# Four sums instead of two for the scattered results of a mixture of experts

## What was changed

There are four sums, and result buffer j always goes to sum j. A send no longer waits for another send's landing; the wait that lets a result buffer be written again is as before. The dense stage fills three sums with zeros instead of one. The join loads four sums for each part, and VectorE adds them in two steps, with 2048 and 1024 elements per partition.

```diff
-SUMS = 2
+SUMS = 4
...
                 if turn.front:
-                    sp.dma_start(sum_b[bass.ds(c * CHUNK, CHUNK), :].rearrange("(t p) d -> p t d", p=P),
-                                 padrow[:, 0:D].unsqueeze(1).to_broadcast([P, TT, D])).then_inc(zero_out, 16)
+                    for s in (sum_b, sum_c, sum_d):
+                        sp.dma_start(s[bass.ds(c * CHUNK, CHUNK), :].rearrange("(t p) d -> p t d", p=P),
+                                     padrow[:, 0:D].unsqueeze(1).to_broadcast([P, TT, D])).then_inc(zero_out, 16)
                 if turn.kind == "first":
-                    sp.dma_start(sum_a[TOKENS:TOKENS + P, :], padrow[:, 0:D]).then_inc(zero_out, 16)
+                    for s in (sum_a, sum_c, sum_d):
+                        sp.dma_start(s[TOKENS:TOKENS + P, :], padrow[:, 0:D]).then_inc(zero_out, 16)
...
             for i in range(JOIN):
                 dve.wait_ge(part_in[i], 16 * SUMS)
+                V.tensor_tensor(part[:, 0:2, i, :], part[:, 0:2, i, :], part[:, 2:4, i, :], ALU.add).then_inc(folded, 1)
+                dve.wait_ge(folded, i + 1)
                 V.tensor_tensor(part[:, 0, i, :], part[:, 0, i, :], part[:, 1, i, :], ALU.add).then_inc(summed, 1)
...
             def send(g, at, j):
-                free = tile_done(sent, g, j, SUMS)
-                apart(pool, tile_done(put_set, g, j), tile_done(y_done, g, j), *([(free[0], free[1] * 16)] if free else []))
+                apart(pool, tile_done(put_set, g, j), tile_done(y_done, g, j))
                 G.indirect_dma_start(out=sums[j % SUMS],
...
-            pool.wait_ge(zero_out, 16 * (CHUNKS + 1))
+            pool.wait_ge(zero_out, 16 * 3 * (CHUNKS + 1))
```

More of the change, by code:

```diff
@@ L141, in build @@
     listed = nc.dram_tensor("listed", (LISTED, XW), F32, kind="Internal").ap()
-    sum_a, sum_b = sums = [nc.dram_tensor(f"sum_{n}", (TOKENS + P, D), F32, kind="Internal").ap() for n in "ab"]
+    sum_a, sum_b, sum_c, sum_d = sums = [nc.dram_tensor(f"sum_{n}", (TOKENS + P, D), F32, kind="Internal").ap() for n in "abcd"]
     ctx = ExitStack()
@@ L321, in build @@
         put_set = [sem(f"put_set{j}") for j in range(GROUP)]
+        folded = sem("folded")
         summed = sem("summed")
```

## What the kernel has to compute

```python
def _L0_ffn_ref(hidden_states, gate_w, expert_gate_up, expert_down, ...):
    x = hidden_states.reshape(-1, H)
    routing_probs = softmax(x @ gate_w.T)
    topk_w, topk_idx = top_k(routing_probs, K)             # K = 4 of E = 16
    topk_w = topk_w / topk_w.sum(axis=-1, keepdims=True)
    combine = (one_hot(topk_idx, E) * topk_w[..., None]).sum(1)
    shared = _silu_mul(x @ shared_gate_up.T, SI) @ shared_down.T
    shared = shared * sigmoid(x @ shared_gate_vec.T)

    def step(acc, ew):
        w_gu, w_d, cw = ew
        h = _silu_mul(x @ w_gu.T, I)                       # I = 176
        return (acc + h @ w_d.T * cw[:, None], None)
    sparse, _ = scan(step, zeros_like(x), (expert_gate_up, expert_down, combine.T))
    return shared + sparse

x = x + _L0_attn_ref(_layernorm(x), ...)                   # x: 2 x 2048 x 256, f32
x = x + _L0_ffn_ref(_layernorm(x), ...)
```

## Where the time went without the edit

| what | value |
|---|---|
| time, median of three runs | 1127.63 us |
| profiled execution: time, span | 1135.92 us, 1133.1 us |
| TensorE (PE) busy, share of the span | 941.4 us, 83% |
| GpSimd (POOL) busy | 608.6 us, 54% |
| VectorE (DVE) busy | 679.0 us, 60% |
| mean granted TensorE clock | 0.93 |
| sends to sum_a, to sum_b | 72 of 1552 ns, 72 of 1551 ns on GpSimd |
| chain that ended last: transfers into sum_a, into sum_b | 11%, 8% of the span |
| loads of the join from sum_a, sum_b: issue to landing | 12.1 us, 13.6 us, 512 KB each, 8 of each |

### One profiled run, no edit

One profiled execution on the slowest core, in us unless ns is written; L12 is line 12 of the kernel. 1 busy time (PEld: TensorE's weight loads), 2 busy tenths in 40 slices (PEclk: granted clock), 3 DMA queues, 4 the chain that ended last, 5 costly groups with the idle time before them and its releaser, 6 DMA issues.

```text
span 1133.1 us, 20588 instructions
## 1 busy us (share of the span) xinstructions
PE 941.4 (83%) x5544; PEld 814.8 (72%) x5545; DVE 679.0 (60%) x1614; ACT 483.6 (43%) x1023; POOL 608.6 (54%) x479
## 2 busy tenths in 40 slices
PE   3189989989989989989989978189999999999930
PEld 3078878877877876876877756179888888888830
DVE  4765965956957847848848738645444444444423
ACT  3445435335325326327327205345545555554520
POOL 4043348448357447457367374536666666666640
PEclk9599989989989989989989979689999999999975
DMA  7200102102102111111110152947677666666659
GB/s 297 75 1 19 35 9 80 56 10 75 53 21 81 37 36 66 37 47 55 37 56 28 38 199 92 301 102 119 115 118 118 115 116 117 121 115 112 104 114 375
DMA packets 73296, 104.80 MB, mean 92 GB/s; under 512 B 8336, under 2 KB 61712, under 8 KB 72752
## 3 DMA queue, kind: packets, MB, share of 16 engines
q0 software_dynamic: 26928, 37.90, 18.7%
q1 hardware_dynamic: 45184, 62.31, 17.5%
q10 hardware_dynamic: 1152, 4.19, 0.9%
HBM read 49.05 MB, written 55.31 MB: 92 GB/s over the span
## 4 chain that ended last, share of the span: by engine, by line
issue 31%; POOL 25%; DMA 23%; PE 10%; DVE 5%; ACT 2%; SPq 2%; POOLq 1%; DVEq 0%; ACTq 0%
DMA sum_a<-ysb,put_now 11%; POOL hid_lo L1286 9%; PE ring L468 9%; DMA sum_b<-ysb,put_now 8%; POOL listed L1341 8%; POOL res L1334 4%; DMA part<-sum_b 2%; POOL sum_a L1349 2%; POOL sum_b L1349 2%; DMA eraw<-w_down 1%; PE scr L468 1%; DMA wraw<-w 1%; DVE wlo L1011 1%; SPq L457 1%; POOL sc L1321 1%
## 5 line engine op out<-in xcount | busy, mean ns | idle before, releaser
L1286 POOL TENSOR_TENSOR hid_lo<-hid,hid_hi 128x512 fp32r<-128x512 f32 x112 | 160.2, 1438 | 205.5 <-ACT hid_hi L710 205.1
L1228 DVE SCALAR_TENSOR_TENSOR eh<-eg,xg,ring 128x176 f32<-128x176 f32 x144 | 57.2, 397 | 170.9 <-ACT eg L842 164.1
L1349 POOL DMA_INDIRECT sum_a<-ysb,put_now x72 | 111.7, 1552 | 87.4 <-DMA sum_a<-ysb,put_now 44.5
L468 PE MATMUL ring<-y_hi,whi 128*128 128x512 f32 x256 | 109.0, 426 | 50.5 <-DVE hid L934 25.8
L1341 POOL DMA_INDIRECT listed<-xrow,slot_u x128 | 128.9, 1007 | 37.1 <-issue 37.1
L1349 POOL DMA_INDIRECT sum_b<-ysb,put_now x72 | 111.7, 1551 | 56.8 <-DMA sum_b<-ysb,put_now 29.9
L468 PE MATMUL ring<-feat_hi,whi 128*128 128x512 f32 x288 | 117.5, 408 | 17.5 <-DVE hid L934 14.9
L468 PE MATMUL ring<-whi,hid_hi 128*128 128x256 f32 x448 | 127.8, 285 | 1.4 <-POOL hid_lo L1286 1.4
L468 PE MATMUL ring<-wlo,hid_hi 128*128 128x256 f32 x448 | 126.9, 283 | 0.0
L468 PE MATMUL ring<-whi,hid_lo 128*128 128x256 f32 x448 | 126.9, 283 | 0.0
L717 ACT ACTIVATE gate<-ring 128x512 f32<-128x512 f32 x112 | 66.0, 596 | 125.5 <-PE ring L468 125.4
(11 more groups left out here) (195 smaller groups left out, 2422.1 us busy)
## 6 DMA issues: line engine op xcount, KB each, us to landing
xg<-listed SPq DMA_DIRECT2D x144, 144.0 KB, 2.8
eraw<-w_up SPq DMA_DIRECT2D x16, 352.0 KB, 7.0
xin<-x SPq DMA_DIRECT2D x8, 512.0 KB, 3.5
sum_b<-padrow SPq DMA_DIRECT2D x8, 512.0 KB, 3.8
sum_a<-x SPq DMA_DIRECT2D x8, 512.0 KB, 3.0
part<-sum_a SPq DMA_DIRECT2D x8, 512.0 KB, 12.1
part<-sum_b SPq DMA_DIRECT2D x8, 512.0 KB, 13.6
out<-part ACTq DMA_DIRECT2D x8, 512.0 KB, 6.7
```

Of the source, the lines that this page charges most:

```text
L468: mm = pe.matmul(out, lhs[a], rhs[b], start=first and n == 0, stop=last and n == 2)
L1228: V.scalar_tensor_tensor(eh[:, b, :], eg[:, b, :], xg[:, odd * GROUP + j, bass.ds(expert + WCOL, 1)], ring[:, 1, b, EI:2 * EI], ALU.mult, ...
L1286: G.tensor_tensor(hid_lo[:, f, :], hid[:, silu.events[turn.kind].index(event) % 2, :], hid_hi[:, f, :].bitcast(F32), ALU.subtract).then_in ...
L1349: G.indirect_dma_start(out=sums[j % SUMS], out_offset=bass.IndirectOffsetOnAxis(ap=put_now[:, at:at + 1], axis=0), in_=ysb[:, j, :], in_of ...
```

## Expected

It took landing waits as the expert stage's limit, TensorE as the next, and bytes as the join's. Gain 19 us (15 + 4) against loss 23.5 us (20 + 2.5 + 1): about 4 us slower, predicted 1131.5 us, range 1119 to 1141 us.

## On the chip

New time over old: 1.0091, so slower.

The kernel with four sums takes 1141.22 us, the median of 16 runs, against 1130.07 us for the kernel before, also of 16 runs. The ratio is 1.0091 with a 95% interval of 1.007 to 1.0112, which is 8 to 13 us slower. The forecast was a loss of about 4 us, most likely within half a per cent.

What follows compares the result with a forecast made beforehand.

Steps and rivals of the forecast that it cites:

- a loss of about 4 us, most likely within half a per cent: Whole kernel: about 4 us slower; chances 0.20 faster by over 0.5%, 0.43 within 0.5%, 0.37 slower by over 0.5%.
- That waiting for a landing set the pace of the sends, and that TensorE would be the next limit: Expert stage: sends wait for landings; GpSimd alone needs 1.86 us a list, TensorE 2.25 to 2.42 us, so TensorE limits next.
- That TensorE's idle time, at most 20 us, would give back 15 us: Expert stage, 800 to 1087 us: idle time of 3.43 us in 50 makes at most 20 us, 15 us counted as gain.
- That the last sends would close up by 4 us: End of the expert stage: last send at 1094.08 us, TensorE's end near 1087.5 us; less bunching counted as 4 us gained.
- 19 us were counted: Expert stage: total gain of 19 us, from 15 us of TensorE idle time and 4 us at the last sends.
- That the join is bound by bytes, with 20 us for the loads and 2.5 us for the additions: Join: 8.4 MB of extra loads at about 419 GB/s add 20 us; an addition behind the last load adds 2.5 us.
- That the extra fills cost about 1 us: Dense stage: 8.4 MB of extra zeros go out where transfers are mostly idle, counted as 1 us of loss.
- 23.5 - 19 = 4.5 us were counted: Whole kernel: loss of 23.5 us from join and fills against a gain of 19 us, told as about 4 us slower.

## Review

### Why the forecast had the right direction and too small a size

**Main cause.** The change speeds up the expert stage by 15 us and lengthens the join behind it by 23 us, and the join has nothing to hide in. With the longer join alone the kernel took 1155.51 us, a ratio of 1.0236 to the kernel before; with the sends to four sums and a join of only two of them, which leaves half of the experts' results out, it took 1116.77 us, a ratio of 0.9899. By the profiles the join grew from 39.0 to 62.1 us, and the time from the first to the last send fell from 343.5 to 328.7 us.

**That waiting for a landing set the pace of the sends, and that TensorE would be the next limit: right.** The chain of waits follows the work back in time, at each step to what let it go. Between 800 and 1050 us transfers into the sums held 66% of it, and with four sums TensorE holds 91%. The transfers themselves did not land sooner (3.8 to 4.7 us after their issue, against 3.9 to 4.0 us before), so it is the wait between sends that went. In those 250 us TensorE is busy for 245.5 us instead of 234.4 us, and 1736 of its matmuls are recorded instead of 1662, 4.5% more; first the kernel before, then the kernel after:

```profile
800.00:1050.00 250.00, 234.41 (x1662) 217.03 (x1661) 118.79 (x416) 128.15 (x416) 161.27 (x104) 1.00 0.69 116
```

```profile
800.00:1050.00 250.00, 245.46 (x1736) 228.41 (x1735) 124.10 (x435) 133.69 (x434) 167.66 (x109) 1.00 0.71 121
```

**That TensorE's idle time, at most 20 us, would give back 15 us: this is the step that failed, in its size.** These are TensorE's last matmuls, of the kernel before and of the kernel after:

```profile
1087.47 0.28 PE L468 MATMUL scr<-ew_hi,ht_lo 96*128 x1
```

```profile
1072.11 0.28 PE L471 MATMUL scr<-ew_hi,ht_lo 96*128 x1
```

From the first send to the end of the last matmul it took 1072.39 - 746.24 = 326.15 us, against 1087.75 - 750.60 = 337.15 us before, so it gave back 11.0 us. TensorE does not run without gaps in the kernel after either: 4.5 of the 250 us stay idle, 2.4 us of them in three gaps for which the profile shows no wait, as before, and 1.6 us in waits for VectorE (ht_lo). The forecast gave no reason for counting 15 of the 20 us. The bound itself was a little high, as it came from a single window: 800 to 850 us had 3.43 us of idle time in 50, while the 250 us from 800 to 1050 us had 250 - 234.4 = 15.6 us, that is 3.1 in 50 and 18 in 287.

**That the last sends would close up by 4 us: right.** The last send now starts 1074.89 - 1072.39 = 2.5 us behind TensorE's last matmul, where it came 1094.08 - 1087.75 = 6.3 us behind it; that is 3.8 us. With the 11.0 us it makes the gain of 14.8 us, where 19 us were counted.

**That the join is bound by bytes, with 20 us for the loads and 2.5 us for the additions: right.** A part takes 6.28 us instead of 3.75 us; times eight the difference is 20.2 us. The larger addition that now precedes the last one takes 2.29 us. A part moves four loads and one store of 524,288 bytes each, 2.62 MB, at 417 GB/s, the rate of before within a per cent. With the larger addition left out the six parts measured still took 6.35 us each, so VectorE does not set the pace. The Trainium skill (DMA: Bandwidth & Descriptors, section Bandwidth) reports 425 GB/s for a load of 16 MB that GpSimd issues on a core alone, and derives a ceiling of 435 GB/s. The join's mix of loads and stores comes near both with 417 GB/s; by that ceiling, as an estimate, another order of the same transfers would have about 4% to gain, and no run here tried one.

**That the extra fills cost about 1 us: not contradicted, but too small to be measured.** With the fills alone the ratio was 1.0004, with an interval of 0.9977 to 1.0031, so at most 3.5 us. In that profile the transfers are busy for 15 to 32% of the dense stage up to 700 us, and no engine waits for a fill.

**The sum.** With the terms as measured, 23.1 - 14.8 = 8.3 us of loss, where 23.5 - 19 = 4.5 us were counted. The outcome, a loss of over half a per cent, had been given a chance of 0.37 and came second to the 0.43 for a change within half a per cent; the 4 us by which the gain was overestimated are what lies between the two. The remaining 2 us to the measured 0.9% lie inside its interval of 8 to 13 us and were not traced to anything. The medians leave no large part unexplained: the sends with the short join gained 1130.68 - 1116.77 = 13.9 us and the longer join alone cost 1155.51 - 1130.68 = 24.8 us, together 10.9 us of loss, against 1141.22 - 1130.07 = 11.2 us for the whole change. Both kernels hold the extra fills, so that these count twice; alone they moved the median by 1.4 us, towards faster, which is inside the noise.

### What to carry to other kernels

Splitting an accumulator to take away a wait moves work to where the pieces are joined: price the join first, by the bytes and the rate of the stage that does it, and ask what that stage has to hide behind. Here the extra pair of sums costs 8.4 MB of loads, 20 us at 417 GB/s, in a stretch where no engine has other work, while the wait it removes was worth only 15 us because the next limit, TensorE, lay 4 to 5% below. When two limits lie that close, read the idle time of the next one over the whole stage, and count on some of it staying.

### What the runs showed of the hardware that had not been expected

A send keeps GpSimd for 1.55 us, and the next one starts 1.86 us after the start of the first when nothing else holds it, so in these kernels 128 rows of 1 KB go out every 1.86 us at best. With four sums a third send starts 3.7 us after the first, about when the first lands, and the later sends of a group take longer: from issue to landing 3.8 us for sum_a, 4.2 us for sum_c and 4.7 us for sum_d, against 4.0 us for sum_a and 3.9 us for sum_b before. The Trainium skill (DMA: Bandwidth & Descriptors, section Anatomy of one DMA — SWDGE (gpsimd) path) puts the fixed cost of such a transfer mainly into the confirmation that its last byte has landed, not into its setup. The trace agrees in so far as 128 KB would take 0.3 us at the rate of the join, out of the 3.8 to 4.7 us; how the rest divides no run here shows.

The dense stage differs by more between single executions than the fills cost: the first send came at 740.10 us in the profile with the fills alone and at 750.60 us in the kernel before. It came at 748.67 us in the profile with the longer join alone, which has the same fills, so the fills are not the reason. The windows show another granted clock of TensorE. This is the stretch from 400 to 500 us, the kernel before first and the kernel with the fills alone second:

```profile
400.00:500.00 100.00, 90.20 (x483) 75.99 (x482) 65.85 (x144) 38.72 (x59) 55.45 (x47) 0.93 0.12 41
```

```profile
400.00:500.00 100.00, 92.91 (x534) 79.79 (x535) 64.76 (x139) 38.51 (x59) 61.25 (x53) 0.98 0.17 62
```

At a mean granted clock of 0.98 instead of 0.93, 534 instead of 483 matmuls are recorded in the same 100 us; as the two executions are not at the same point of their work there, the clock need not be the whole of that difference. In slices of 10 us the clock stands at 1.00, the upper of its two levels (2.4 GHz), except at 0.75, 0.91, 0.84 and 0.82 in the slices from 400, 410, 480 and 490 us of the kernel before, and at 0.83 in the slice from 400 us with the fills alone. The falls at 400 and 480 us come in slices in which TensorE was busy for 6.49 of 10 us. That the clock is the whole reason for the 10 us is not shown. A comparison of two single profiles from end to end would have called the fills a gain of 10 us; the spans from send to send and from the last send to the end repeat within 0.6 us across all kernels that share the stage.
